# One pool of seven PSUM banks with planned places, and norms, top-4 weights and slots moved off VectorE, in a one-core transformer layer

## The chip, the core and the metric

The kernel runs on one core of a Trainium2 chip. The metric is the time of one execution on the device, in microseconds (us); three executions are shown. The engines: TensorE (PE; PEld is its weight load), VectorE (DVE), ScalarE (ACT), GpSimd (POOL), and SyncE (SP), which issues most transfers. Each works through a queue of its own in order and waits on semaphores that the others raise.

## What is computed

One layer over 4 batches of 1024 rows with 256 columns:

```python
h = layernorm(x) * (1 + ca) + sa
x = x + ga * attention(h)     # 16 query heads, 4 key/value heads, 128 wide, rotary, causal, head_scale, Wo
h = layernorm(x) * (1 + cb) + sb
x = x + gb * experts(h)       # router over 32 experts, softmax, top 4, weights divided by their sum,
                              # silu(h @ gate) * (h @ up) @ down
```

The six rows sa, ca, ga, sb, cb, gb come from a small product for each batch.

## The kernel before

It has three stages. A short first one (`prepare`) splits weights and makes the modulation rows. The attention stage (`attention`) is most of the time. The last stage gathers rows by expert, runs the experts and sums the four results of each row; the change alters there only the type and the pitch of the table of indices that it reads (`at_all`).

In the attention stage the unit is a tile `n` of 128 rows and one key/value head, 128 tiles in all (`TILES`), with 8 tiles (`T`) to a head and 32 (`NTILE`) to a batch. For a tile, PE computes the `scores` of four query heads (products in three terms, `three`, L534 to L536, and the causal mask, L593) into one or two PSUM banks, DVE takes the row maximum (`max`, L807), ACT the exponential (`exp`, L718). Then for each of up to 8 column blocks PE transposes the four probabilities (`turn`, L602), ACT copies the high part (`turned high`, L726), DVE subtracts to get the low part (`turned low`, L813), and PE multiplies with the values (`values`, into `o_ps`). `out high` and `out low` (L732, L824) do the same for the result, `out` multiplies by Wo and DVE adds it up (`sum`, L838 and L841). For each group of four tiles there are six projections (`project`), five of which pass through the rotary chain: ACT copy, two swap transfers on SP's queue, three POOL operations of 512 columns (`rot sin`, `rot sum`, `rot low`: L1010, L1017, L1023), one DVE operation (L801), one ACT cast (L709). `scores` waits for `rot low`.

Two further chains come once for each of the 32 row tiles, at the border between two batches. The first norm for the batch ahead: `stats` (DVE), `rstd` (POOL), `center` (DVE, L856), `turn z` (PE, L632), `shift` (DVE, two operations, L864), `shift high` (ACT, L738), `shift low` (POOL, L1054). The second norm and the router, once the last head of the batch has been added up: `add` (POOL, L1041, L1043), `stats2` (DVE), `rstd2` (POOL, L1062, L1064), `norm2` (DVE, L884, L887), `turn h` (PE, L640), `copy h` (ACT, L745), `logits` (PE), `top`, `hot`, `weights`, `slots` (DVE, L893 to L928), `weigh` (ACT, L752), `rank` (PE, L657, L658) and four `scatter` transfers that POOL issues (L1070). The last stage needs all the scatters and the stored rows `h2`.

The order on every engine is written by a planner (`plan`, with the steps, due times and costs in `jobs`, in units of 10 ns): it takes, again and again, the step that can begin first, with the earlier due time where two tie, and the result is fixed when the program is built. `scores` use four PSUM banks in a rotation of their own (`BANKS`, `banks_held`); all other PE results go around a ring of three banks (`NRING`), so that a fill waits for the reader of the third fill before it:

```python
if e == "PE" and kind in FILLING and len(fills) >= NRING:
    needs = needs + emptied(fills[-NRING])
```

## Time and profile before

| what | us |
|---|---|
| median of 3 executions (2399.54 to 2400.05) | 2399.62 |
| the profiled execution, whole | 2399.8 |
| its span, first to last instruction | 2397.6 |
| PE busy | 1992.7 |
| DVE busy | 1661.1 |
| ACT busy | 1153.4 |
| POOL busy | 1148.2 |

The span leaves out 2.2 us around the instructions. "Busy" is a sum over one engine; the engines overlap, so what bounds the kernel is read stretch by stretch. A matmul's end is modelled, so a PE that is busy for 99% may still lose a little between matmuls. PEclk is the granted TensorE clock as a share of 2.4 GHz.

### The profile page before, as it was taken

How to read it: one execution, taken by the hardware profiler on the slowest of the kernel's cores; microseconds unless marked ns; L12 is line 12 of the kernel's file. 1: busy time of each engine (PE TensorE's matmuls, PEld its weight loads, DVE VectorE, ACT ScalarE, POOL GpSimd, SP SyncE). 2: the span in 40 equal slices, each digit the busy share in tenths (PEclk: the TensorE clock that was granted, in tenths of full speed). 3: DMA queues.
4: the chain of work that ended last, by engine and by line, in shares of the span. 5: the costliest groups of instructions: out<-in, count | busy, mean ns of one | idle time of the engine just before them, and what ended most of it. 6: DMA issues, size and time to landing. Idle time of an engine off the chain costs nothing. (4 is left out here: it accounts for less than half of the span.)

```text
span 2397.6 us, 41188 instructions
## 1 busy us (share of the span) xinstructions
PE 1992.7 (83%) x11973; PEld 1670.7 (70%) x11974; DVE 1661.1 (69%) x3502; ACT 1153.4 (48%) x2699; POOL 1148.2 (48%) x1207
## 2 busy tenths in 40 slices
PE   4599999988999998899999988999998549998000
PEld 3488888777888887778888777888886447776000
DVE  4477777897777789877777887777778624433666
ACT  1256665555566564555566544565564224444000
POOL 0534343666233356644353666243345345553776
PEclk8699999999999999999999999999999879999555
DMA  8321221223121213121221212121213165556443
GB/s 307 91 65 30 66 76 23 89 49 91 27 71 23 71 41 97 28 86 32 67 76 23 80 40 69 50 68 26 67 36 87 48 164 163 162 162 152 147 144 116
DMA packets 131875, 198.24 MB, mean 83 GB/s; under 512 B 43156, under 2 KB 94228, under 8 KB 126744
## 3 DMA queue, kind: packets, MB, share of 16 engines
q1 hardware_dynamic: 90760, 127.84, 18.7%
q0 software_dynamic: 17920, 37.84, 6.2%
q10 hardware_dynamic: 23024, 30.41, 4.0%
q8 instruction: 91, 1.49, 0.3%
q14 instruction: 80, 0.66, 0.1%
HBM read 109.43 MB, written 44.65 MB: 64 GB/s over the span
## 5 line engine op out<-in xcount | busy, mean ns | idle before, releaser
L718 ACT ACTIVATE room_probs<-s_ps,negmax 128x896 f32<-128x896 f32 (+7 forms) x512 | 380.8, 745 | 268.3 <-DVE negmax L807 265.0
L1010 POOL TENSOR_TENSOR room_plain<-room_plain 128x512 f32<-128x512 f32 x160 | 206.7, 1292 | 582.5 <-DMA room_plain<-room_plain 580.6
L813 DVE TENSOR_TENSOR pt<-ring,pt 128x512 fp32r<-128x512 f32 x576 | 388.4, 685 | 117.8 <-ACT pt L726 115.3
L726 ACT CAST pt<-ring 128x512 fp32r<-128x512 f32 x576 | 332.6, 588 | 220.1 <-PE ring L602 119.8
L807 DVE TENSOR_REDUCE negmax<-s_ps 128x1 f32<-128x896 f32 (+7 forms) x512 | 379.0, 750 | 50.7 <-PE s_ps L593 48.7
L602 PE MATMUL ring<-ident_sb,room_probs 128*128 128x128 f32 x2304 | 334.3, 277 | 9.5 <-DVE ysum L841 4.5
L534 PE MATMUL s_ps<-kbuf,qbuf 128*128 128x512 f32 (+3 forms) x768 | 294.4, 383 | 27.1 <-POOL qbuf L1023 19.9
L602 PEld LDWEIGHTS ring<-ident_sb,room_probs 128*128 128x128 f32 x2304 | 269.6, 142 | 48.8 <-DVE ysum L841 11.5
L534 PE MATMUL o_ps<-pt,vbuf 128*128 128x512 f32 x576 | 258.5, 449 | 19.1 <-DVE pt L813 18.1
L536 PE MATMUL s_ps<-kbuf,qbuf 128*128 128x512 f32 (+3 forms) x768 | 268.0, 349 | 0.0
L535 PE MATMUL s_ps<-kbuf,qbuf 128*128 128x512 f32 (+3 forms) x768 | 267.1, 348 | 0.0
L841 DVE SCALAR_TENSOR_TENSOR ysum<-ring,rrow,ysum 128x256 f32<-128x256 f32 x480 | 231.2, 482 | 24.1 <-PE ring L536 5.2
L536 PE MATMUL o_ps<-pt,vbuf 128*128 128x512 f32 x576 | 228.2, 396 | 0.0
L535 PE MATMUL o_ps<-pt,vbuf 128*128 128x512 f32 x576 | 227.6, 395 | 0.0
L1017 POOL TENSOR_TENSOR rot<-rot,room_plain 128x512 f32<-128x512 f32 x160 | 206.4, 1290 | 12.9
L1399 POOL DMA_INDIRECT xg<-h,ids x160 | 151.2, 945 | 122.2 <-PE bank L1423 48.9
L1023 POOL TENSOR_TENSOR qbuf<-rot,qbuf 128x512 fp32r<-128x512 f32 x128 | 164.2, 1283 | 67.2 <-ACT qbuf L709 67.1
L1070 POOL DMA_INDIRECT idtab<-tok,slot_all x128 | 126.3, 987 | 127.3 <-DVE runsum L928 95.4
L534 PEld LDWEIGHTS s_ps<-kbuf,qbuf 128*128 128x128 f32 x768 | 148.0, 193 | 52.7 <-POOL qbuf L1023 29.7
L801 DVE TENSOR_TENSOR rot<-ring,room_plain 128x512 f32<-128x512 f32 x160 | 110.2, 689 | 92.9 <-ACT room_plain L701 92.9
L534 PE MATMUL ring<-wobuf,o_r 128*128 128x256 f32 x512 | 156.4, 305 | 17.0 <-DVE pt L813 8.7
L1487 DVE TENSOR_TENSOR act_out<-bank,sig 128x96 f32<-128x96 f32 x160 | 41.3, 258 | 179.4 <-ACT sig L1464 174.4
(187 smaller groups left out, 4555.2 us busy)
## 6 DMA issues: line engine op xcount, KB each, us to landing
room_plain<-room_plain SPq DMA_DIRECT2D x320, 128.0 KB, 2.3
wbuf<-wsplit SPq DMA_DIRECT2D x15, 1536.0 KB, 7.0
ydram<-y ACTq DMA_DIRECT2D x80, 256.0 KB, 2.6
wobuf<-wosplit SPq DMA_DIRECT2D x15, 1024.0 KB, 9.5
room_plain<-in_L_attn_x_dram SPq DMA_DIRECT2D x8, 512.0 KB, 4.2
xagain<-in_L_attn_x_dram SPq DMA_DIRECT2D x32, 128.0 KB, 2.3
h<-hrow SPq DMA_DIRECT2D x32, 128.0 KB, 1.8
x<-ysum SPq DMA_DIRECT2D x8, 512.0 KB, 4.2
```

The source lines that it names most:

```text
L534: pe.matmul(out, a(0), w(0), start=start, stop=False)
L535: pe.matmul(out, a(0), w(1), start=False, stop=False)
L536: return pe.matmul(out, a(1), w(0), start=False, stop=stop)
L602: last = pe.transpose(into[:, h * P:(h + 1) * P], turned_from(n, h, j * P, (j + 1) * P), ident_sb[:])
L718: act.activation(turned_from(n, h, 0, w), scored(s, 0, w), ACT.Exp, bias=negmax[:, s % 8:s % 8 + 1], scale=1.0, accum_out=lsum[:, n % 4, h ...
L726: act.copy(pt[:, a % 2, 0, :], bank("turn", n, j)).then_inc(pthi_done, 1)
L807: dve.tensor_reduce(negmax[:, s % 8:s % 8 + 1], scored(s, 0, w), AX_X, ALU.max, negate=True).then_inc(max_done, 1)
L813: dve.tensor_tensor(pt[:, a % 2, 1, :], bank("turn", n, j), f32(pt[:, a % 2, 0, :]), ALU.subtract).then_inc(pt_emptied, 1)
L841: dve.scalar_tensor_tensor(out=t, in0=y, scalar=r, in1=t, op0=ALU.mult, op1=ALU.add).then_inc(sum_done, 1)
L1010: pool.tensor_tensor(swapped[:, r % 2, :], swapped[:, r % 2, :], sin_sb[:, c * CW:(c + 1) * CW], ALU.mult).then_inc(sin_done, 1)
L1017: pool.tensor_tensor(rot[:, r % 2, :], rot[:, r % 2, :], swapped[:, r % 2, :], ALU.add).then_inc(rot_done, 1)
L1023: pool.tensor_tensor(rot_dest(p, unit, 1), rot[:, r % 2, :], f32(rot_dest(p, unit, 0)), ALU.subtract).then_inc(rotlo_done, 1)
```

## The change

**PSUM.** Seven banks form one tensor `banks`. `plan` now picks the place of each fill as well: `vacant` looks through the banks that a step may use and takes the one whose last reader is done first. `scores` may use banks 0 to 3, in fixed pairs where they need two; every other fill may use all seven, with 0.2 us (`BORROW`) held against the first four. In the finished plan 446 of the 1152 other fills stand in a bank of the first four, and of the 512 `scores` 223 have at least one fill of another kind as the one that they must wait for. Before, `scores` waited for `exp` alone. The number of semaphore waits on PE is the same in both programs (1461).

**Norms.** `center`, `shift` and `norm2` become ACT operations with a pointer for scale and one for bias (`Identity`); POOL makes the bias, with two operations more in `rstd` and two more in `rstd2`. The second modulation leaves `norm2`: `copy h` applies it in the transposed form, two ACT operations of 128 columns for one copy of 256, and `shift2` on POOL, two operations of 256 columns, applies it to the rows that are stored. `store h` waits for `shift2`.

**Top 4 and slots.** The index goes straight into `at_all`; `diff` is replaced by a negated maximum on ACT and a bias in the exponential; the division by the sum is done once for all tiles after the stage. The base of each expert's slots is added by a third matmul in `rank`; one addition and one cast fall away.

```diff
-NRING, NPT = 3, 2
+NPT, BORROW = 2, 20
 HOP, LEAD = 4, 400
...
-            add("DVE", ("center", b, t), key, 32, [("rstd", b, t // CH), later(at, *z_free)])
+            add("ACT", ("center", b, t), key, 33, [("rstd", b, t // CH), later(at, *z_free)])
             add("PE", ("turn z", b, t), key, 24, [("center", b, t), later(at, *hf_free), ht_free])
-            add("DVE", ("shift", b, t), key, 64, [("turn z", b, t), later(at, *hf_free)])
+            add("ACT", ("shift", b, t), key, 50, [("turn z", b, t), later(at, *hf_free)])
             add("ACT", ("shift high", b, t), key, 31, [("shift", b, t), ht_free])
             add("POOL", ("shift low", b, t), key, 70, [("shift high", b, t)])
-        add("SP", ("mod", b), BEGIN[tile(T // 2)] - 500, 90, [later(b, "norm2", b - 1, T - 1)], 150)
+        add("SP", ("mod", b), BEGIN[tile(T // 2)] - 500, 90, [later(b, "shift2", b - 1, T - 1)], 150)
...
             add("DVE", ("stats2", b, t), key, 55, [("add", n), later(at >= 2, "norm2", *two)])
-            add("POOL", ("rstd2", b, t), key, 160, [("stats2", b, t)])
-            add("DVE", ("norm2", b, t), key, 80, [("rstd2", b, t), ("mod", b), later(at >= 2, "store h", *two), later(at >= 2, "turn h", *two)])
-            add("SP", ("store h", b, t), key, 30, [("norm2", b, t)], 180)
+            add("POOL", ("rstd2", b, t), key, 130, [("stats2", b, t)])
+            add("ACT", ("norm2", b, t), key, 33, [("rstd2", b, t), later(at >= 2, "store h", *two), later(at >= 2, "turn h", *two)])
             add("PE", ("turn h", b, t), lazy, 24, [("norm2", b, t), later(at, "logits", *one)])
-            add("ACT", ("copy h", b, t), lazy, 30, [("turn h", b, t)])
-            add("PE", ("logits", b, t), lazy, 60, [("copy h", b, t), later(at, "weights", *one), later(at, "slots", *one)])
-            add("DVE", ("top", b, t), lazy, 90, [("logits", b, t)])
-            add("DVE", ("hot", b, t), lazy, 80, [("top", b, t)])
-            add("ACT", ("weigh", b, t), lazy, 30, [("top", b, t)])
-            add("DVE", ("weights", b, t), lazy, 30, [("weigh", b, t)])
-            add("PE", ("rank", b, t), lazy, 20, [("hot", b, t)])
-            add("DVE", ("slots", b, t), lazy, 110, [("rank", b, t)])
+            add("ACT", ("copy h", b, t), lazy, 50, [("turn h", b, t)])
+            add("POOL", ("shift2", b, t), lazy, 150, [("turn h", b, t), ("mod", b)])
+            add("SP", ("store h", b, t), lazy, 30, [("shift2", b, t)], 180)
+            add("PE", ("logits", b, t), lazy, 60, [("copy h", b, t), later(at, "weigh", *one), later(at, "slots", *one)])
+            add("DVE", ("top", b, t), lazy, 80, [("logits", b, t)])
+            add("DVE", ("hot", b, t), lazy, 75, [("top", b, t)])
+            add("ACT", ("weigh", b, t), lazy, 65, [("top", b, t)])
+            add("PE", ("rank", b, t), lazy, 25, [("hot", b, t)])
+            add("DVE", ("slots", b, t), lazy, 80, [("rank", b, t)])
             for j in range(TOPK):
                 add("POOL", ("scatter", b, t, j), lazy, 126, [("slots", b, t)])
...
-            free = banks_held(s)
             add("PE", ("scores", n, h), key, score_work(n),
-                [("rot low", "K", unit), ("rot low", f"Q{h}", unit), later(free is not None, "exp", (free or 0) // G, (free or 0) % G)])
+                [("rot low", "K", unit), ("rot low", f"Q{h}", unit)])
...
+    if kind == "scores":
+        return [("exp", *which)]
...
-FILLING = ("turn z", "turn h", "logits", "rank", "turn", "out", "project")
+FILLING = ("scores", "turn z", "turn h", "logits", "rank", "turn", "out", "project")
+SCORED, BANKS = 4, 7
+
+
+def places(what):
+
+    if what[0] != "scores":
+        return [(bank,) for bank in range(BANKS - 1, -1, -1)]
+    wide = what[1] % T >= T // 2
+    return [(0, 1), (2, 3)] if wide else [(bank,) for bank in range(SCORED)]
...
+    last, where, before = [None] * BANKS, {}, {}
+
+    def vacant(what):
+
+        found = None
+        for place in places(what):
+            held = [need for bank in place if last[bank] for need in emptied(last[bank])]
+            if all(need in done for need in held):
+                ready = max([0] + [done[need] + HOP for need in held])
+                due = ready + BORROW * (what[0] != "scores" and place[0] < SCORED)
+                if found is None or due < found[0]:
+                    found = due, ready, place
+        return found and found[1:]
+
...
-                if e == "PE" and kind in FILLING and len(fills) >= NRING:
-                    needs = needs + emptied(fills[-NRING])
                 if all(need in done for need in needs):
-                    ready = max([free[e]] + [done[need] + HOP for need in needs])
+                    ready, place = max([free[e]] + [done[need] + HOP for need in needs]), None
+                    if e == "PE" and kind in FILLING:
+                        found = vacant(what)
+                        if not found:
+                            continue
+                        ready, place = max(ready, found[0]), found[1]
...
+        if place:
+            where[what] = place
+            before[what] = {last[bank] for bank in place if last[bank]}
+            for bank in place:
+                last[bank] = what
...
+ORDER, PLACE, BEFORE, _ = plan()
...
             def store_h(b, t):
-                sp.wait_ge(norm_steps, 2 * (b * T + t + 1))
+                sp.wait_ge(shift_steps, 2 * (b * T + t + 1))
                 sp.dma_start(h2[b, t * P:(t + 1) * P, :], hrow[:, t % 2]).then_inc(h_stored[t % 2], 16)
...
                 bank_free("rank", b, t)
                 into = bank("rank", b, t)[:, 0:E]
                 pe.matmul(into, ones[:], runsum[:], start=True, stop=False)
+                pe.matmul(into, ones[:], ebase_b[:], start=False, stop=False)
                 pe.matmul(into, tri_sb[:], mask[:], start=False, stop=True).then_inc(rank_filled, 1)
...
+            def center(b, t):
+                act.wait_ge(rstd_done, b * 2 + t // CH + 1)
+                if b * T + t:
+                    act.wait_ge(zt_filled, b * T + t)
+                act.activation(z[:], xacc[:, t, :], ACT.Identity, bias=rstd[:, 2, t:t + 1], scale=rstd[:, 1, t:t + 1]).then_inc(z_done, 1)
+
+            def shift(b, t):
+                act.wait_ge(zt_filled, b * T + t + 1)
+                if b * T + t:
+                    act.wait_ge(hlo_done, b * T + t)
+                for k in range(KD):
+                    last = act.activation(hf[:, k, :], bank("turn z", b, t)[:, k * P:(k + 1) * P], ACT.Identity,
+                                          bias=modp[:, 0, k, b:b + 1], scale=modp[:, 1, k, b:b + 1])
+                last.then_inc(zt_emptied, 1)
...
+            def norm2(b, t):
+                at = b * T + t
+                act.wait_ge(rstd2_done, at + 1)
+                if at >= 2:
+                    act.wait_ge(h_stored[t % 2], 16 * (at // 2))
+                    act.wait_ge(h_turned, at - 1)
+                act.activation(hrow[:, t % 2], ysum[:, t, :], ACT.Identity, bias=rstd2[:, t % 2, 3:4], scale=rstd2[:, t % 2, 1:2]).then_inc(norm_done, 1)
+
             def copy_h(b, t):
                 at = b * T + t
                 act.wait_ge(h_turned, at + 1)
                 if at:
                     act.wait_ge(logits_filled, at)
-                act.copy(hcol[:].rearrange("p k c -> p (k c)"), bank("turn h", b, t)[:, 0:D]).then_inc(h_copied, 1)
+                for k in range(KD):
+                    last = act.activation(hcol[:, k, :], bank("turn h", b, t)[:, k * P:(k + 1) * P], ACT.Identity,
+                                          bias=modp[:, 3, k, b:b + 1], scale=modp[:, 4, k, b:b + 1])
+                last.then_inc(h_copied, 1)
 
             def weigh(b, t):
                 at = b * T + t
-                act.wait_ge(top_steps, 4 * (at + 1))
-                if at:
-                    act.wait_ge(weight_steps, 2 * at)
-                act.activation(e4[:], diff[:], ACT.Exp, accum_out=esum[:, 0:1]).then_inc(weighed, 1)
+                act.wait_ge(top_steps, 3 * at + 2)
+                act.activation(negtop[:], top[:, 0:1], ACT.Copy, scale=-1.0).then_inc(weighed, 1)
+                act.wait_ge(weighed, 2 * at + 1)
+                act.activation(w4_all[:, at, :], top[:, 0:TOPK], ACT.Exp, bias=negtop[:], accum_out=esum[:, at:at + 1]).then_inc(weighed, 1)
...
             def find_top(b, t):
                 at = b * T + t
                 dve.wait_ge(logits_filled, at + 1)
                 dve.tensor_copy(logits[:], bank("logits", b, t)[:, 0:E]).then_inc(top_steps, 1)
-                dve.wait_ge(top_steps, 4 * at + 1)
+                dve.wait_ge(top_steps, 3 * at + 1)
+                if at:
+                    dve.wait_ge(weighed, 2 * at)
                 dve.max(top[:], logits[:]).then_inc(top_steps, 1)
-                dve.wait_ge(top_steps, 4 * at + 2)
-                dve.max_index(top_at[:], top[:], logits[:]).then_inc(top_steps, 1)
-                dve.tensor_scalar(diff[:], top[:, 0:TOPK], top[:, 0:1], None, ALU.subtract).then_inc(top_steps, 1)
+                dve.wait_ge(top_steps, 3 * at + 2)
+                dve.max_index(at_all[:, at, :], top[:], logits[:]).then_inc(top_steps, 1)
...
             def set_slots(b, t):
                 at = b * T + t
                 dve.wait_ge(rank_filled, at + 1)
-                dve.tensor_tensor(slot[:], bank("rank", b, t)[:, 0:E], ebase_sb[:], ALU.add).then_inc(slot_steps, 1)
-                dve.wait_ge(slot_steps, 5 * at + 1)
-                dve.tensor_tensor(slots[:], hot[:], slot[:].rearrange("p (o e) -> p o e", o=1).broadcast_to([P, TOPK, E]),
+                dve.tensor_tensor(slots[:], hot[:], bank("rank", b, t)[:, 0:E].rearrange("p (o e) -> p o e", o=1).broadcast_to([P, TOPK, E]),
                                   ALU.mult).then_inc(slot_steps, 1)
-                dve.wait_ge(slot_steps, 5 * at + 2)
-                dve.tensor_reduce(slot_f[:], slots[:], AX_X, ALU.add).then_inc(slot_steps, 1)
-                dve.wait_ge(slot_steps, 5 * at + 3)
-                dve.tensor_copy(slot_all[:, at, :], slot_f[:]).then_inc(slot_steps, 1)
+                dve.wait_ge(slot_steps, 3 * at + 1)
+                with nc.allow_low_precision(reason="one term of the sum is not zero, and it is a whole number below 2 ** 24"):
+                    dve.tensor_reduce(slot_all[:, at, :], slots[:], AX_X, ALU.add).then_inc(slot_steps, 1)
...
+            dve.wait_ge(weighed, 2 * B * T)
+            placed(dve.reciprocal(esum[:], esum[:]))
+            w = w4_all[:, 0:B * T, :]
+            placed(dve.tensor_tensor(w, w, esum[:].rearrange("p (t o) -> p t o", o=1).broadcast_to([P, B * T, TOPK]), ALU.mult))
...
-                pool.tensor_tensor(rstd2[:, t % 2, 1:2], rstd2[:, t % 2, 0:1], mhalf[:, 0:1], ALU.pow).then_inc(rstd2_steps, 1)
+                    pool.wait_ge(norm_done, at - 1)
+                r = rstd2[:, t % 2]
+                pool.tensor_tensor(r[:, 0:1], mv2[:, t % 2, 1:2], eps[:, 0:1], ALU.add).then_inc(rstd2_steps, 1)
+                pool.tensor_tensor(r[:, 2:3], mv2[:, t % 2, 0:1], minus[:, 0:1], ALU.mult).then_inc(rstd2_steps, 1)
+                pool.wait_ge(rstd2_steps, 3 * at + 2)
+                pool.tensor_tensor(r[:, 1:2], r[:, 0:1], mhalf[:, 0:1], ALU.pow).then_inc(rstd2_steps, 1)
+                pool.wait_ge(rstd2_steps, 3 * at + 3)
+                pool.tensor_tensor(r[:, 3:4], r[:, 2:3], r[:, 1:2], ALU.mult).then_inc(rstd2_done, 1)
+
+            def shift2(b, t):
+                at = b * T + t
+                pool.wait_ge(h_turned, at + 1)
+                pool.wait_ge(row_mod_loaded, 48 * (b + 1))
+                pool.tensor_tensor(hrow[:, t % 2], hrow[:, t % 2], mod[:, 1, :], ALU.mult).then_inc(shift_steps, 1)
+                pool.wait_ge(shift_steps, 2 * at + 1)
+                pool.tensor_tensor(hrow[:, t % 2], hrow[:, t % 2], mod[:, 0, :], ALU.add).then_inc(shift_steps, 1)
 
...```

Two places of the built order. On DVE, the top-4 part of the fourth row tile of batch 0. Names: `top`, `hot`, `slots` are the router's, `pt` the probabilities' low part, `negmax` the row maximum, `ysum` the output sums. Before:

```order
L893 COPY logits<-ring 128x32
L895 MAX top<-logits 128x8
L897 MAX_INDEX top_at<-top,logits 128x8
L898 TENSOR_SCALAR diff<-top 128x4
L813 TENSOR_TENSOR pt<-ring,pt 128x512
L903 CAST at_all<-top_at 128x4
L905 TENSOR_TENSOR hot<-at_all,iota_sb 128x128
L908 TENSOR_REDUCE mask<-hot 128x32
L913 RECIPROCAL esum<-esum 128x1
L915 TENSOR_SCALAR w_all<-e,esum 128x4
```

Now:

```order
L901 COPY logits<-banks 128x32
L905 MAX top<-logits 128x8
L907 MAX_INDEX at_all<-top,logits 128x8
L880 SCALAR_TENSOR_TENSOR ysum<-banks,rrow,ysum 128x256 x2
L912 TENSOR_TENSOR hot<-at_all,iota_sb 128x128
L915 TENSOR_REDUCE mask<-hot 128x32
```

Four of DVE's small operations are gone from this piece (L898, L903, L913, L915 of before), and other work stands between the index and `hot`.

On POOL, the end of the attention stage, from the scatters of the last but one row tile; `ysum` is `add`, `rstd` is `rstd2`, `idtab` a scatter, `hrow` is `shift2`. Before:

```order
L1070 DMA idtab<-tok,slot_all 131072x1 x8
L1041 TENSOR_TENSOR ysum<-ysum,mod 128x256
L1043 TENSOR_TENSOR ysum<-ysum,xagain 128x256
L1062 TENSOR_TENSOR rstd<-mv,eps 128x1
L1064 TENSOR_TENSOR rstd<-rstd,mhalf 128x1
L1070 DMA idtab<-tok,slot_all 131072x1 x4
```

Now:

```order
L1034 TENSOR_TENSOR ysum<-ysum,mod 128x256
L1036 TENSOR_TENSOR ysum<-ysum,xagain 128x256
L1078 DMA idtab<-tok,slot_all 131072x1 x4
L1059 TENSOR_TENSOR rstd<-mv,eps 128x1
L1060 TENSOR_TENSOR rstd<-mv,minus 128x1
L1062 TENSOR_TENSOR rstd<-rstd,mhalf 128x1
L1064 TENSOR_TENSOR rstd<-rstd 128x1
L1070 TENSOR_TENSOR hrow<-hrow,mod 128x256
L1072 TENSOR_TENSOR hrow<-hrow,mod 128x256
L1078 DMA idtab<-tok,slot_all 131072x1 x4
```

The last `add` has moved ahead of the four scatters of the tile before; the last `rstd2` still stands behind them, and `shift2` stands ahead of the last scatters.

## Rows read from the trace of the kernel before

**Rows 1.** Busy time of each engine by stretch (us, number of instructions), granted clock, DMA

```profile
core 0: us, PE busy (x) PEld busy (x) DVE busy (x) ACT busy (x) POOL busy (x), PEclk, DMA share, GB/s
440.00:600.00 160.00, 139.23 (x819) 113.84 (x818) 139.05 (x336) 80.53 (x185) 107.55 (x122) 0.97 0.29 80
620.00:880.00 260.00, 258.98 (x1599) 219.41 (x1599) 192.35 (x332) 155.70 (x330) 100.39 (x98) 1.00 0.17 46
900.00:1060.00 160.00, 138.06 (x830) 114.69 (x829) 137.91 (x330) 79.70 (x184) 98.57 (x111) 0.97 0.28 76
1340.00:1500.00 160.00, 139.74 (x825) 114.39 (x823) 135.46 (x319) 80.60 (x188) 105.65 (x118) 0.97 0.26 71
1795.00:1905.00 110.00, 83.33 (x484) 68.00 (x482) 86.82 (x221) 45.53 (x102) 54.74 (x68) 0.94 0.20 53
```

**Rows 2.** PE's waits, 440 to 600: who, total us, times, longest

```profile
PE s_ps L534 <- POOL qbuf L1023: 3.5, 5, 1.2
...
PE s_ps L534 <- ACT room_probs L718: 1.7, 4, 0.7
```

**Rows 3.** PE's waits, 900 to 1060

```profile
PE s_ps L534 <- POOL qbuf L1023: 3.7, 4, 1.6
...
PE s_ps L534 <- ACT room_probs L718: 0.9, 2, 0.7
```

**Rows 4.** PE's waits, 1340 to 1500

```profile
PE s_ps L534 <- POOL qbuf L1023: 3.8, 4, 1.3
...
PE s_ps L534 <- ACT room_probs L718: 1.0, 2, 0.8
```

**Rows 5.** Groups of DVE by line, whole run: busy us, mean ns | idle before

```profile
L856 DVE TENSOR_SCALAR z<-room_plain,mv,rstd 128x256 f32<-128x256 f32 x32 | 24.7, 771 | 2.8 <-PE ring L632 2.8
...
L864 DVE TENSOR_SCALAR hf<-ring,modp 128x128 f32<-128x128 f32 x64 | 23.1, 403 | 6.3 <-POOL ht L1054 3.5 <-PE ring L632 2.8
...
L887 DVE SCALAR_TENSOR_TENSOR hrow<-hrow,rstd,mod 128x256 f32<-128x256 f32 x32 | 21.8, 680 | 1.1
L884 DVE SCALAR_TENSOR_TENSOR hrow<-ysum,mv,mod 128x256 f32<-128x256 f32 x32 | 21.5, 671 | 1.0 <-POOL rstd L1064 1.0
...
L898 DVE TENSOR_SCALAR diff<-top 128x4 f32<-128x4 f32 x32 | 14.5, 454 | 0.0
...
L915 DVE TENSOR_SCALAR w_all<-e,esum 128x4 f32<-128x4 f32 x32 | 13.8, 431 | 1.1
...
L903 DVE CAST at_all<-top_at 128x4 f32<-128x4 uint32 x32 | 9.1, 284 | 0.1
...
L927 DVE CAST slot_all<-slot_f 128x4 uint32<-128x4 f32 x32 | 8.1, 255 | 1.1
...
L920 DVE TENSOR_TENSOR slot<-ring,ebase_sb 128x32 f32<-128x32 f32 x32 | 5.8, 181 | 1.2 <-PE ring L658 1.2
...
L913 DVE RECIPROCAL esum<-esum 128x1 f32<-128x1 f32 x32 | 4.9, 153 | 0.3
```

**Rows 6.** Groups of PE and POOL by line, whole run

```profile
L1062 POOL TENSOR_TENSOR rstd<-mv,eps 128x1 f32<-128x1 f32 x32 | 6.2, 195 | 14.9 <-DVE mv L874 14.8
...
L657 PE MATMUL ring<-runsum,ones 128*128 128x32 bf16 x32 | 5.9, 185 | 13.7 <-DVE pt L813 6.4 <-DVE mask L908 5.3 <-DVE ysum L841 2.0
```

**Rows 7.** Groups of ACT and POOL, shapes kept apart, whole run

```profile
L718 ACT ACTIVATE room_probs<-s_ps,negmax 128x256 f32<-128x256 f32 x64 | 30.3, 476 | 21.9 <-DVE negmax L807 21.8
...
L718 ACT ACTIVATE room_probs<-s_ps,negmax 128x128 f32<-128x128 f32 x64 | 23.6, 368 | 20.4 <-DVE negmax L807 19.0
...
L745 ACT COPY hcol<-ring 128x256 f32<-128x256 f32 x32 | 12.0, 376 | 23.4 <-PE ring L640 23.4
```

**Rows 8.** Timeline of POOL at the stage's end: start us, us

```profile
1903.92 0.96 POOL L1070 DMA_INDIRECT idtab<-tok,slot_all  x1 [0.30 <-issue]
1904.90 0.73 POOL L1041 TENSOR_TENSOR ysum<-ysum,mod 128x256 f32<-128x256 f32 x1
1905.72 0.72 POOL L1043 TENSOR_TENSOR ysum<-ysum,xagain 128x256 f32<-128x256 f32 x1
```

**Rows 9.** Timeline of DVE there

```profile
1899.32 1.00 DVE L841 SCALAR_TENSOR_TENSOR ysum<-ring,rrow,ysum 128x256 f32<-128x256 f32 x2
```

193 lines of the change are left out of this document (70 added, 123 removed).

## The prediction, made before the change was run

> **What bounds the kernel now.** I read the busy time of each engine by stretch first, because a share over the whole span mixes stages. In the middle of a batch, 620 to 880, PE is busy for 258.98 of 260 us and DVE for 192.35, 74% of PE's time [rows 1]: PE bounds it, and no other engine is near. At the border between two batches, where the norms and the router come on top, PE is busy for only 139.23, 138.06 and 139.74 us of 160, and DVE for 139.05, 137.91 and 135.46 [rows 1]. There two engines in fixed orders have the same load, and each waits for the other. The reader is to see that PE's time without work lies at these three borders, 20.8, 21.9 and 20.3 us, and in the last stretch, 1795 to 1905, 26.7 us.
>
> Then PE's waits say for whom. POOL (the end of the rotary chain) and ACT (the exponential) hold it for 3.5 and 1.7 us at the first border, 3.7 and 0.9 at the second, 3.8 and 1.0 at the third [rows 2, 3, 4]. What is left is DVE's, in a dozen small entries: 20.8 - 5.2 = 15.6, 21.9 - 4.6 = 17.3, 20.3 - 4.8 = 15.5, together 48.4 us. The clock adds something that these waits do not hold: it was granted at 0.97 over each border and at 1.00 in the middle of a batch [rows 1]; it falls to the lower level of 1.2 GHz after PE has waited. (1 - 0.97) x 160 = 4.8 us each, 14.4 us together.
>
> **What leaves DVE.** The ten groups that go are 24.7 + 23.1 + 21.8 + 21.5 + 14.5 + 13.8 + 9.1 + 8.1 + 5.8 + 4.9 = 147.3 us [rows 5], 36.8 us for each batch, nearly all at its border. DVE's work at a border becomes 139.05 - 36.8 = 102.2 us beside 139.2 us of PE: 73%, the share of the middle of a batch, where PE waits for 1.0 us in 260. So I take all 48.4 us of DVE's waits as gone, and with them the lower clock, 14.4 us: **62.8 us**. Bounds: none of it, if the waits come from the order of the steps and not from the load; and for the other end the rate of matmuls, 1599 in 260 us or 6.15 per us in the middle, by which the 819, 830 and 825 of the borders would take 133.2, 135.0 and 134.1 us, 77.7 us less than 480.
>
> **The last stretch**, 1795 to 1905, has no batch behind it. DVE's last sum ends at 1899.32 + 1.00 = 1900.3, and the last `add` begins at 1904.90, behind a scatter that began at 1903.92 [rows 8, 9]: 4.6 us of POOL's queue. In the new order `add` stands ahead of those four scatters, but the `rstd2` that it leads to stands behind them, so I give this stall 0: `add` is no longer late, `rstd2` is next. Of the other 26.7 - 4.6 = 22.1 us the borders' share of DVE's waits, 48.4 in 480 or 10%, would be 11 us of 110; I take **10 us**. Bounds 0 and 22. After the last sum, `rstd2` is two operations longer (2 x 0.195 [rows 6]) and `norm2` is one of 0.476 [rows 7] for two whose mean is 0.671 and 0.680 [rows 5]; I take 0. `shift2` stands between `turn h` and the last scatters, but they wait for top, hot, rank and slots on DVE anyway, which is longer than its 1.45 us; if not, it costs 1.45 once.
>
> **What is added.**
> - PE: one matmul more in each of 32 `rank` steps. A like one shows 0.185 us [rows 6], 5.9 us if nothing overlapped, 0 if all did. PE is the bound, matmuls overlap in part: minus 3.
> - ACT: by the nearest rows, the exponential with a pointer as bias, 256 columns take 0.476 us and 128 take 0.368; the copy that falls away took 0.376 [rows 7]. A tile costs `center` and `norm2` 0.95, `shift` 0.74, `copy h` 0.74 - 0.38, the negated maximum at most 0.37: 2.4 us, 19.4 us for a batch. ACT's 80.53 becomes 100 of about 140 us, 71%: covered by the 60 us in which it stands idle, and without that cover it would cost its own 19.4.
> - POOL: `shift2` is two operations like `add`'s, 0.73 + 0.72 us [rows 8], and `rstd2` two more of 0.195 [rows 6]: 1.84 us for a tile, 14.7 for a batch. POOL's 107.55 becomes 122 of about 140 us, 88%, now the fullest engine beside PE. Behind each `shift2` in its queue stand rotary steps and scatters, and `scores` waits for the rotary chain. At a load of 107.55 in 160 PE waited 3.5 us for it [rows 2]. I take 2 us more for each border, minus 6; bounds 0 and 3 x 14.7 = 44.
> - SP: `store h` now waits for `shift2`, and swaps stand behind it in the queue; it moves no more bytes. This is part of POOL's term.
> - The start: `center` and `shift` on ACT are about 0.1 us slower in a chain of four tiles, and `rstd` is two operations longer: minus 1.
> - The pool of banks in the middle of a batch: PE can get back 1.0 us in 260, some 5 in the stage. I take 0. The division by the sum after the stage is two operations of DVE off every wait: 0.
>
> One rule speaks against moving this to ACT. The copy of 256 columns took 0.376 us and the exponential, with one pointer operand, 0.476 [rows 7]. The Trainium skill, "ScalarE: Activation LUTs", section "What ACT_TABLE_LOAD costs", gives about 93 ns for each such operand; the trace agrees for the first, 100 ns, and has no operation with two. By it the six `Identity` operations of a tile would take 0.56 us more, 18 us in all four batches, and if all of that lay on the path the sum would be 2355.
>
> **Sum** against the profiled execution's 2399.8: 62.8 + 10 - 3 - 6 - 1 = 62.8 us less, **2337**. The median shown, 2399.62, lies 0.2 below that execution, which changes nothing. About 0.2%, 5 us, is what a measurement of this kernel can tell from no change.
>
> **Rivals.**
> 1. *POOL becomes the bound at the borders.* The same DVE work goes, but every `shift2` and longer `rstd2` lies in front of the rotary chain: 44 us instead of 6, and 5.9 for `rank`: 62.8 + 10 - 5.9 - 44 - 1 = 21.9 less, **2378**. For it: 122 us of work for 140, 32 scatters of 0.96 us with a gap of 0.30 before each [rows 8], which are not in the busy time. Against: POOL stood idle for 52 us of the border.
> 2. *Everything is recovered.* The borders run at the middle's rate, 77.7, and the last stretch gives 15: 77.7 + 15 - 3 - 1 = 89 less, **2311**. For it: PE shows busy where it waits for less than a matmul's modelled end. Against: the load of POOL.
> 3. *Slower.* The borrowed banks tie PE to DVE where it was free. 223 of 512 `scores` now wait for a fill of another kind, whose reader is mostly DVE's `turned low`, where before they waited for `exp` alone. If each stood 0.4 us behind one more operation in DVE's queue, this would cost 89 us and, with the sum's gain of 62.8, make 2337 + 89 = **2426**; it decides from 62.8 / 223 = 0.28 us each. For it: an order that is planned with costs in steps of 10 ns is only as good as these. Against: 74% load of DVE in the middle, and the bank chosen is the one free first.
> 4. *It does not do what it says:* the waits at the borders are the order's, not the load's, and come back under other names: within 5 us of **2400**.
>
> **How the numbers follow.** Forecast 0.62, rival 1 0.16, rival 2 0.11, rival 3 0.07, rival 4 0.04. The forecast's own range is 2315 to 2360. The range reaches from below rival 2 to past rival 1, **2300 to 2380**; rivals 3 and 4 and the outer tails are left out, near 0.2. Faster by over 0.2%: 0.62 + 0.16 + 0.11, less a little for rival 1's tail, 0.88; within 0.2%: 0.04; slower 0.08.
>
> **What would show it.** DVE busy in the attention stage lower by about 147 us, its load at a border near 73%. PE's idle time in the three borders under 6 us each and its clock there at 0.99 or 1.00. POOL's share at a border near 85%, and PE's waits for the rotary chain 5 to 6 us a border (rival 1: 15 or more). In the middle of a batch PE busy 99% as before; if it is below 97%, with `scores` behind DVE's `pt`, rival 3 is right. `center` near 0.48 us, `shift2` near 0.73 per operation. The last stage begins about 60 us earlier and takes as long as before. I am wrong in the main step if DVE's work has fallen as said and PE's idle time at the borders has not.

## The result and the profile after

The changed kernel takes 2325.38 us (median of 4 runs, 2320.34 to 2326.3) beside 2399.84 us for the kernel before on the same chip: the ratio is 0.968, 95% interval 0.9661 to 0.97. Its profiled execution, the shortest of the four, took 2320.34 us, the span 2318.5 us. Forecast were 2337 us, with a range of 2300 to 2380.

Busy time by stretch comes first, as [rows 1] before. The five stretches stand where the same work now lies: first border, middle of a batch, second and third border, last stretch.

```profile
core 0: us, PE busy (x) PEld busy (x) DVE busy (x) ACT busy (x) POOL busy (x), PEclk, DMA share, GB/s
420.00:580.00 160.00, 155.34 (x989) 130.68 (x987) 130.28 (x298) 110.40 (x272) 131.10 (x170) 1.00 0.31 87
600.00:860.00 260.00, 257.88 (x1599) 219.78 (x1597) 186.89 (x320) 156.77 (x339) 100.13 (x97) 1.00 0.18 47
880.00:1040.00 160.00, 155.02 (x982) 131.38 (x980) 127.44 (x283) 104.90 (x244) 123.65 (x158) 1.00 0.32 83
1300.00:1440.00 140.00, 130.85 (x826) 109.21 (x825) 112.52 (x243) 92.80 (x221) 118.22 (x151) 1.00 0.33 86
1730.00:1820.00 90.00, 80.52 (x494) 65.58 (x492) 71.72 (x164) 53.93 (x123) 63.44 (x95) 1.00 0.24 70
```

In 160 us of the first border TensorE now issues 989 matmuls where it issued 819 [rows 1], is busy for 155.3 us, and its clock is granted in full; in the middle of a batch 260 us hold 1599 matmuls, as before. What is left of TensorE's waits, at the first border (the first fence) and at the third (the second), answers to [rows 2, 4]:

```profile
PE banks L542 <- ACT room_probs L725: 1.1, 1, 1.1
PE banks L608 <- ACT room_probs L725: 1.1, 1, 1.1
PE banks L653 <- ACT hcol L776: 0.9, 1, 0.9
PE o_ps L542 <- DVE pt L852: 0.5, 2, 0.3
...
```

```profile
PE banks L646 <- ACT hrow L768: 2.5, 1, 2.5
PE banks L663 <- DVE mask L915: 1.9, 1, 1.9
PE banks L542 <- POOL qbuf L1016: 1.4, 1, 1.4
...
```

The wait for the rotary chain on POOL, 3.5 us at the first border before [rows 2], is not there any more. At the third border 1.4 us of it are left. VectorE is no longer the one mostly waited for; at the first border ScalarE is, for about 3 us.

The groups of instructions that the change moved or lengthened (busy us, mean ns, idle before) show what the operations cost on their new engines:

```profile
L752 ACT ACTIVATE hf<-banks,modp 128x128 f32<-128x128 f32 x64 | 26.1, 464 | 4.6 <-PE banks L638 3.2 <-POOL ht L1050 1.2
L1070 POOL TENSOR_TENSOR hrow<-hrow,mod 128x256 f32<-128x256 f32 x32 | 23.5, 734 | 4.4 <-PE banks L646 4.4
L745 ACT ACTIVATE z<-room_plain,rstd 128x256 f32<-128x256 f32 x32 | 19.7, 616 | 20.3 <-POOL rstd L1046 19.4 <-PE banks L638 0.8
L768 ACT ACTIVATE hrow<-ysum,rstd 128x256 f32<-128x256 f32 x32 | 19.3, 604 | 18.9 <-POOL rstd L1064 18.9
...
L664 PE MATMUL banks<-ebase_b,ones 128*128 128x32 bf16 x32 | 5.7, 177 | 0.0
L912 DVE TENSOR_TENSOR hot<-at_all,iota_sb 128x128 f32<-128x128 uint32 x32 | 19.1, 598 | 0.3
```

**Where the time went.** The program's rows give a ruler: row tile n (0 to 127, 32 for each batch) ends its `values` with the last of 3 x (n mod 8 + 1) matmuls into `o_ps`. The time from one such end to another, read from each profiled execution, in us:

```
stretch                      before  changed   change
start of the run, to tile 23  420.2    429.6     +9.4
border 1, tile 23 to 39       244.7    219.4    -25.3
middle,   39 to 55            205.5    206.7     +1.2
border 2, 55 to 71            244.6    219.5    -25.1
middle,   71 to 87            206.8    207.2     +0.4
border 3, 87 to 103           244.5    223.3    -21.2
middle,   103 to 119          207.2    205.5     -1.7
last stretch, 119 to 127      120.5    104.2    -16.3
tile 127 to the last scatter   25.2     24.1     -1.1
scatter to the first gather    25.4     25.1     -0.3
gather to the end             453.0    453.8     +0.8
```

Borders 71.6 us, last stretch 16.3, start minus 9.4, the rest about nothing. This table is the yardstick of all that follows. It is coarser than its decimals: a second profile of the changed kernel, on another chip, has 674.3 us for its three borders where this one has 662.2. So a difference of some 10 us between single profiled executions on different chips shows nothing by itself.

### The profile page after: what moved, and what is told of

It reads as the page before. It is cut to its first block and busy times, and to the rows that moved or that the text cites. A ratio compares the mean times of both kernels' runs of the same rounds, so it can differ in the third digit from the quotient of the medians.

```text
span 2318.5 us, 41239 instructions
## 1 busy us (share of the span) xinstructions
PE 1962.5 (85%) x12005; PEld 1660.5 (72%) x12006; DVE 1536.3 (66%) x3154; ACT 1212.8 (52%) x2891; POOL 1202.4 (52%) x1351
## 5 line engine op out<-in xcount | busy, mean ns | idle before, releaser
L1003 POOL TENSOR_TENSOR room_plain<-room_plain 128x512 f32<-128x512 f32 x160 | 206.5, 1291 | 580.8 <-DMA room_plain<-room_plain 580.6
L725 ACT ACTIVATE room_probs<-banks,negmax 128x896 f32<-128x896 f32 (+7 forms) x512 | 379.7, 743 | 202.9 <-DVE negmax L846 201.6
L852 DVE TENSOR_TENSOR pt<-banks,pt 128x512 fp32r<-128x512 f32 x576 | 388.0, 685 | 124.6 <-ACT pt L733 121.0
L846 DVE TENSOR_REDUCE negmax<-banks 128x1 f32<-128x896 f32 (+7 forms) x512 | 378.9, 751 | 80.0 <-PE banks L599 74.6
L733 ACT CAST pt<-banks 128x512 fp32r<-128x512 f32 x576 | 331.7, 589 | 189.0 <-PE o_ps L544 102.8
L608 PE MATMUL banks<-ident_sb,room_probs 128*128 128x128 f32 x2304 | 314.2, 273 | 3.1 <-ACT room_probs L725 2.9
L542 PE MATMUL banks<-kbuf,qbuf 128*128 128x512 f32 (+3 forms) x768 | 281.0, 366 | 18.6 <-POOL qbuf L1016 13.2
L608 PEld LDWEIGHTS banks<-ident_sb,room_probs 128*128 128x128 f32 x2304 | 265.2, 141 | 33.3 <-ACT room_probs L725 4.4
L542 PE MATMUL o_ps<-pt,vbuf 128*128 128x512 f32 x576 | 257.8, 448 | 14.9 <-DVE pt L852 13.8
L544 PE MATMUL banks<-kbuf,qbuf 128*128 128x512 f32 (+3 forms) x768 | 265.6, 346 | 0.0
L543 PE MATMUL banks<-kbuf,qbuf 128*128 128x512 f32 (+3 forms) x768 | 265.5, 346 | 0.0
L880 DVE SCALAR_TENSOR_TENSOR ysum<-banks,rrow,ysum 128x256 f32<-128x256 f32 x480 | 231.1, 481 | 20.8 <-PE banks L544 2.6
L1010 POOL TENSOR_TENSOR rot<-rot,room_plain 128x512 f32<-128x512 f32 x160 | 205.7, 1286 | 14.4
L1016 POOL TENSOR_TENSOR qbuf<-rot,qbuf 128x512 fp32r<-128x512 f32 x128 | 165.1, 1289 | 61.6 <-ACT qbuf L716 61.6
L542 PEld LDWEIGHTS banks<-kbuf,qbuf 128*128 128x128 f32 x768 | 146.8, 191 | 45.2 <-POOL qbuf L1016 17.0
L1561 POOL DMA_INDIRECT yg<-ydram,pos x128 | 129.3, 1010 | 66.9 <-DVE pos L1570 35.2
L543 PEld LDWEIGHTS banks<-kbuf,qbuf 128*128 128x128 f32 x768 | 146.4, 191 | 20.1
```

Source lines behind the costliest of these rows:

```text
L542: pe.matmul(out, a(0), w(0), start=start, stop=False)
L543: pe.matmul(out, a(0), w(1), start=False, stop=False)
L544: return pe.matmul(out, a(1), w(0), start=False, stop=stop)
L608: last = pe.transpose(into[:, h * P:(h + 1) * P], turned_from(n, h, j * P, (j + 1) * P), ident_sb[:])
L725: act.activation(turned_from(n, h, 0, w), scored(s, 0, w), ACT.Exp, bias=negmax[:, s % 8:s % 8 + 1], scale=1.0, accum_out=lsum[:, n % 4, h ...
L733: act.copy(pt[:, a % 2, 0, :], bank("turn", n, j)).then_inc(pthi_done, 1)
```

## The experiments

Twelve kernels ran, in three sets; each set shares its runs of the kernel before, and only ratios are compared across sets: the median of before was 2403.86, 2399.89 and 2414.21 us on them. Stretches are from single profiled executions.

**What made the gain: the work or the banks?** The first kernel keeps all of the change's operations but gives the banks as before it (three in a ring, four in rotation for `scores`).

```diff
...
     if what[0] != "scores":
-        return [(bank,) for bank in range(BANKS - 1, -1, -1)]
-    wide = what[1] % T >= T // 2
-    return [(0, 1), (2, 3)] if wide else [(bank,) for bank in range(SCORED)]
+        return [(SCORED + fills % (BANKS - SCORED),)]
+    return [ROTATION[what]]
```

> The operations as in the changed kernel (nothing more on VectorE than there), but the banks as before it: a ring of three for the fills other than scores, four for the scores in a fixed rotation. Load theory (the borders were bound by VectorE, and what was taken off VectorE is the gain): 2330 to 2345 us, at most 20 us above the changed kernel, VectorE's wait in front of TensorE gone at the three borders. Bank theory (TensorE waited because its ring turned too slowly; the planned pool is the gain): 2385 to 2400 us, near the kernel before. Between the two, about 2360 us: each part needs the other.

Measured: 2362.32 us, ratio 0.9819 (0.9776 to 0.9862), 1.8% of the 3.2 to 3.4%. That is the case named between the two theories, in which each part needs the other. The second kernel does the opposite: the operations of before with the planned pool of seven banks.

> The seven banks in one pool with the planner's choice, but every operation on the engine that had it before. Load theory: 2390 to 2405 us, as before, since VectorE still has 139 us of work in 160 us at a border and TensorE waits for it at the same places. Bank theory: 2340 to 2365 us. If the work and the banks add without touching each other, this run's gain and the gain of the operations alone sum to the 74 us of the whole change.

Measured: 2385.94 us, ratio 0.9928 (0.9903 to 0.9953), 0.7%: below the range of the load theory, above that of the bank theory. The third keeps the work and the free choice (also that of the `scores` among their four), but no fill may borrow a bank of the scores.

```diff
-        return [(bank,) for bank in range(BANKS - 1, -1, -1)]
+        return [(bank,) for bank in range(BANKS - 1, SCORED - 1, -1)]
```

> The changed kernel, but a fill that is not scores may take banks 4 to 6 only: the choice among free banks stays, borrowing a bank of the scores goes (446 of 1152 such fills borrow in the changed kernel). The fixed ring and rotation cost 37 us against the pool. If the cost lay in the order in which banks are given (the ring hands out the bank filled longest ago even where another is empty), most of it is kept here: 2320 to 2335 us. If seven banks are what matters: 2340 to 2360 us, with TensorE's waits at the borders back as with the fixed ring.

Measured: 2348.85 us, ratio 0.9789 (0.9772 to 0.9806), in the range of "seven banks are what matters", though the wait that it named for this (the fixed ring's) did not come back: the rows have 5.4 us of `o_ps` waiting for VectorE's `pt`. By the ruler:

```
                       before  ring, new work  3 free banks, new work  pool, old work  changed
three borders           733.8           709.9                   681.9           720.5    662.2
three middles           619.5           617.1                   620.6           618.5    619.4
last stretch            120.5           105.6                   111.6           115.1    104.2
```

At the borders the lighter VectorE alone gives 23.9 us and the pool alone 13.3, together 71.6: each needs the other. The whole times say the same, but less of it: 1.8% and 0.7% for the parts and 3.2% for both leave 0.7%, about 16 us, that only the two together give, where the borders of the single profiles leave 34.4. "The pool" is here the choice of banks with the order that the planner then finds, since each of these edits changes both.

Over the lighter work, borrowing is shown: without it the ratio is 0.9789 (0.9772 to 0.9806), with it 0.968 (0.9661 to 0.97). The table puts 19.7 us of that at the borders and 7.4 in the last stretch. The table's 28.0 us for choosing the free bank instead of taking turns are not confirmed by the whole times, whose intervals, 0.9776 to 0.9862 and 0.9772 to 0.9806, overlap. In the last stretch the new work with the ring has nearly all of the gain.

Border 1 shows why the sum is more than the parts. What follows are the rows of busy times over it (us; busy time and count of TensorE, its weight load, VectorE, ScalarE and POOL; granted clock, DMA share, GB/s). The kernel before:

```profile
420.00:665.00 245.00, 223.90 (x1341) 185.67 (x1340) 201.40 (x446) 130.51 (x291) 135.90 (x150) 0.98 0.23 63
```

The ring with the new work, and one of TensorE's waits there:

```profile
426.00:661.00 235.00, 221.06 (x1352) 185.13 (x1351) 174.30 (x362) 144.81 (x334) 149.95 (x187) 0.98 0.25 65
```

```profile
PE banks L678 <- DVE pt L867: 3.7, 3, 2.7
...
```

The pool with the old work, and the changed kernel:

```profile
420.00:660.00 240.00, 220.08 (x1341) 184.62 (x1340) 205.92 (x444) 128.69 (x292) 135.98 (x151) 0.98 0.23 64
```

```profile
430.00:649.00 219.00, 213.71 (x1348) 181.01 (x1347) 171.05 (x362) 142.33 (x331) 149.16 (x186) 1.00 0.25 70
```

With the ring, VectorE has 174 us of work in 235, 74%, and TensorE still idles for 13.9 us where it idles for 5.3 in the changed kernel. L678 is a small fill of the router; it waits at the bank that the ring gives it next until `pt` is read out of it, whatever other bank is empty. These 8.6 us are half of the 16 by which the stretch is longer. The other 7.4 us are TensorE's own busy time for nearly the same matmuls, 221.06 against 213.71. The mean clock of 0.98 against 1.00 explains some 5 of them, (1 - 0.98) x 235; the rest is open. So a few waits cost twice: in themselves, and in the clock after them.

**Is it VectorE's load?** Idle reductions on VectorE were added to the changed kernel, two tied to each turned row tile and two to each second statistics where a border lies, 96 in all. The planner sees their cost.

```diff
+            for i in range(2 * (b > 0)):
+                add("DVE", ("extra", b, t, 0, i), key, 109, [("turn z", b, t)])
...
+            for i in range(2 * (b < B - 1)):
+                add("DVE", ("extra", b, t, 1, i), key, 109, [("stats2", b, t)])
...
+                elif step == "extra":
+                    dve.tensor_reduce(extra[:, i:i + 1], cos_sb, AX_X, ALU.max)
```

> The changed kernel with four idle VectorE reductions (128x1024 to 128x1, 1.1 to 1.2 us each) planned into each row tile where a border lies: 96 of them, some 110 us, 37 us for each of the three borders, about what the change took off VectorE there; nothing but VectorE's time is different (the planner sees their cost). Load theory: 45 to 70 us of the gain go, 2370 to 2395 us, and TensorE waits for VectorE at the three borders again. Theory that the gain comes from the new order and banks and not from VectorE's load: no more than 15 us over the changed kernel, 2325 to 2340 us.

Measured: 2405.05 us, ratio 1.0005 (0.999 to 1.0021): the whole gain gone, past the load theory's own range. But VectorE's timeline says that this run is a poor test:

```profile
568.55 20.34 DVE L955 TENSOR_REDUCE extra<-room_plain 128x1 f32<-128x1024 f32 x18
...
```

Both sorts of reduction stood in one queue of the plan, so that 18 of them piled up at each border and TensorE waited 18.1 us behind them at once. With a queue for each sort none stand more than three in a row:

> As the first kernel with idle reductions, but those tied to the turned rows and those tied to the second statistics are separate queues of the plan, so that none stand more than three in a row (there 18 in a row stood at each border, and TensorE waited 18 us behind them). Same load: 96 reductions, 110 us, 37 us a border, none in the first batch's start and none in the last stretch. Load theory: still 40 to 70 us over the changed kernel, 2365 to 2395 us, in many waits of TensorE for VectorE of 1 to 3 us; the last stretch (from 1711 to 1815 us in the changed kernel) as short as there. Theory that the block alone cost the time: 2320 to 2345 us.

Measured: 2372.07 us, ratio 0.9886 (0.9869 to 0.9902), within the range of the load theory. The group of the reductions; the busy times of border 1; TensorE's longest waits in it:

```profile
L955 DVE TENSOR_REDUCE extra<-room_plain 128x1 f32<-128x1024 f32 x96 | 112.4, 1208 | 0.0
```

```profile
426.00:660.00 234.00, 218.08 (x1330) 182.97 (x1330) 200.58 (x390) 142.28 (x330) 147.82 (x185) 0.98 0.23 66
```

```profile
PE banks L669 <- DVE pt L858: 4.6, 1, 4.6
PE o_ps L548 <- DVE pt L858: 4.3, 6, 1.3
```

The three borders take 706.5 us, 44.3 more than in the changed kernel. By the trace 78 of the 96 reductions begin there; the other 18 begin ahead of them, 12 of these in the middles of batches, which take 11.1 us more (630.5 for 619.4). The last stretch, which has none of them, takes 103.5 (104.2). Nothing but VectorE's time was added, and the time rose where it was added: the load is a cause. By the whole times, 0.9886 against 0.968, some 49 us are lost for 112.4 us of idle work, a little under half a us for each. The order of the other steps moves with such an edit too, and no run holds it still. The first run shows what the same amount costs when a plan bunches it.

**Does POOL cost anything at the borders?**

```diff
-                pool.tensor_tensor(hrow[:, t % 2], hrow[:, t % 2], mod[:, 1, :], ALU.mult)
+                pool.tensor_tensor(hrow[:, t % 2, 0:1], hrow[:, t % 2, 0:1], mod[:, 1, 0:1], ALU.mult)
```

(the addition likewise, and the planner's cost 45 for 150)

> The changed kernel with the two GpSimd operations of the second modulation on one column of 256 (it leaves out that modulation of the stored rows): some 1.4 us less for each of 32 row tiles, 45 us off GpSimd. Forecast's term (GpSimd's added work costs 6 us at the borders): 2315 to 2322 us, 3 to 8 us under the changed kernel. GpSimd is the bound at the borders: 15 us or more under it. Theory that TensorE is at its floor there: within 3 us of it, but for the end of the last stretch.

Measured: 2327.34 us, ratio 0.97 (0.9683 to 0.9716): nothing gained. The borders take 223.7, 223.6 and 222.1 us (219.4, 219.5, 223.3 in the changed kernel). This kernel leaves out the second modulation of all but one column of the stored rows, and POOL is busy for 33.6 us less (1168.8 for 1202.4). That buys no time: nothing is seen of the term of 6 us.

**Why does the run start late?** Center and shift of batch 0 go back to VectorE, the other batches stay.

```diff
-            add("ACT", ("center", b, t), key, 33, [("rstd", b, t // CH), later(at, *z_free)])
+            add("ACT" if b else "DVE", ("center", b, t), key, 33, [("rstd", b, t // CH), later(at, *z_free)])
...
```

> The changed kernel with center and shift of batch 0 on VectorE again (eight row tiles; the other batches as changed). The first batch starts 8 to 9 us later in the changed kernel than before it. Theory that the longer path of a row tile through ScalarE (center 0.62 us and two shift parts of 0.46 us for some 0.4 and 0.3 us on VectorE) feeds the projections of the first batch late: 4 to 9 us less than the changed kernel, 2313 to 2320 us, the wait of project K 1 at about 111 us goes back to that of before. Theory that POOL's new order alone (two rotary parts ahead of the low shift of row tile (0,7)) delays it: the start stays within 2 us of the changed kernel. A third: VectorE is the busier engine at the start, and the time rises by up to 5 us.

Measured: 2325.15 us, ratio 0.9688 (0.9648 to 0.9728), above the 2313 to 2320 us of the first theory. The start is back (419.8 us to tile 23, 420.2 before), yet the whole is no shorter: the middle of the third batch and the third border together take 437.0 against 430.5 us, and the last stretch 107.5 against 104.2. All engines' orders come from one plan; the edit reordered what follows. What made the start late is in POOL's timeline, the low parts of row tiles (0,5), (0,6) and (0,7), in the kernel before and in the changed one (there with ScalarE's high part of (0,5) ahead):

```profile
96.88 0.78 POOL L1054 TENSOR_TENSOR ht<-hf,ht 128x256 fp32r<-128x256 f32 x1
...
101.29 0.73 POOL L1054 TENSOR_TENSOR ht<-hf,ht 128x256 fp32r<-128x256 f32 x1
...
105.67 0.73 POOL L1054 TENSOR_TENSOR ht<-hf,ht 128x256 fp32r<-128x256 f32 x1
```

```profile
95.22 0.41 ACT L760 CAST ht<-hf 128x256 fp32r<-128x256 f32 x1
...
97.61 1.26 POOL L1003 TENSOR_TENSOR room_plain<-room_plain 128x512 f32<-128x512 f32 x1
98.83 1.26 POOL L1016 TENSOR_TENSOR qbuf<-rot,qbuf 128x512 fp32r<-128x512 f32 x1
100.05 1.27 POOL L1010 TENSOR_TENSOR rot<-rot,room_plain 128x512 f32<-128x512 f32 x1
101.28 0.73 POOL L1050 TENSOR_TENSOR ht<-hf,ht 128x256 fp32r<-128x256 f32 x1
...
106.47 0.72 POOL L1050 TENSOR_TENSOR ht<-hf,ht 128x256 fp32r<-128x256 f32 x1
...
111.08 0.72 POOL L1050 TENSOR_TENSOR ht<-hf,ht 128x256 fp32r<-128x256 f32 x1
```

TensorE's longest wait from 85 to 135 us, before and after:

```profile
PE s_ps L534 <- POOL qbuf L1023: 4.2, 2, 4.0
```

```profile
PE banks L542 <- POOL qbuf L1016: 10.7, 2, 6.2
```

ScalarE has (0,5)'s high part done at 95.63, but its low part starts at 101.28: three rotary operations of 1.27 us stand before it in POOL's queue, which did not stand there before; the later row tiles follow 5.2 and 5.4 us late, until TensorE, at the second projection of K and then at the scores, waits 10.7 us where it waited 4.2. With its smaller waits it stands for 12.0 us from 85 to 135 us, where it stood for 8.6. Then the clock: over 100 to 130 us it was granted at 0.67, 0.50 and 0.76, where before it was 0.52, 1.00 and 1.00. That is 0.59 x 10 = 5.9 us of full speed less; with the 3.4 us of waits it makes up the 9.4 us, and the clock is the larger part. The operation on ScalarE ahead of the first late one on POOL is hardly late: (0,5)'s high part ends at 95.63 for 95.06 + 0.41 = 95.47 before. This speaks for the plan's new order on POOL as the cause. It is not shown alone: the run with center and shift on VectorE also has the old order on POOL back, and shows only that the two together are the cause.

**The end, and a kernel that might beat both.** The edit for the start together with one for the end of the stage: the scatters of row tile (3,6) wait in the plan for `rstd2` of (3,7), and the second shift of (3,7) for the last scatters.

```diff
-                add("POOL", ("scatter", b, t, j), lazy, 126, [("slots", b, t)])
+                add("POOL", ("scatter", b, t, j), lazy, 126, [("slots", b, t), later((b, t) == (B - 1, T - 2), "rstd2", b, t + 1)])
```

> Center and shift of batch 0 on VectorE (which gave the start 8.5 us, but let the order change so that as much was lost in the third border and the last), and the last two row tiles' work on GpSimd reordered: rstd2 of row tile (3,7) ahead of the four scatters of (3,6), its second shift behind the last scatters. Expected at the end: the last scatter comes 4 to 6 us sooner behind the last values matmul (24.1 us there in the changed kernel). In all 2310 to 2322 us if the loss at the later borders repeats, 2305 to 2312 if it was chance of that one order.

Measured: 2321.26 us, ratio 0.9677 (0.9657 to 0.9697), within the range for the case that the later loss repeats, and not apart from the change. From tile 127 to the last scatter it takes 19.7 us (24.1), but from there to the first gather 27.5 (25.1). Four kernels on one more chip followed it up, the changed kernel itself among them:

> The changed kernel unaltered, as the yardstick on this chip for the three beside it, which differ from it by less than one per cent: 2325 us, within 4.

Measured: 2333.35 us, ratio 0.9661 (0.9647 to 0.9675).

> The changed kernel with one edit in the plan: the scatters of row tile (3,6) come behind rstd2 of (3,7). In the changed kernel those four scatters stand 4.3 us in front of rstd2, which was ready; so the last scatter and the start of the next part come 4 us sooner, 2321 us. In the run before this one the second shift of (3,7) was also moved behind the last scatters, and of 4.4 us gained at the last scatter only 2 were left at the first gather; theory: the store of that shift's row tile gates the gathers, and left in its place nothing is given back. If the next part waits for something else (the tables that VectorE makes from the last counts): no more than 2 us.

Measured: 2332.7 us, ratio 0.966 (0.9643 to 0.9677): no gain. The last scatter comes 20.3 us after tile 127, the first gather another 29.4 us later, 49.7 in all against 49.8 beside it. What takes the time is in the timeline of the queues, the last store of `h` (SyncE) and the expert weights (ScalarE), and in SyncE's wait for the store. In the changed kernel (its first execution):

```profile
1832.11 0.32 SPq L496 DMA_DIRECT2D h<-hrow  x1
1833.18 0.33 ACTq L822 DMA_DIRECT2D room_probs<-in_gate_up_dram  x1
1833.55 1.66 ACTq L822 DMA_DIRECT2D room_probs<-in_gate_up_dram  x3
```

```profile
SPq L534 <- DMA h<-hrow: 1.4, 1, 1.4
```

and with `rstd2` ahead:

```profile
1843.11 0.34 ACTq L822 DMA_DIRECT2D room_probs<-in_gate_up_dram  x1
1843.48 2.45 ACTq L822 DMA_DIRECT2D room_probs<-in_gate_up_dram  x3
1846.02 0.32 SPq L496 DMA_DIRECT2D h<-hrow  x1
```

```profile
SPq L534 <- DMA h<-hrow: 9.1, 1, 9.1
```

The store used to be issued before the four weight loads of 768 KB; now these come first, and the store's landing is waited for 9.1 us instead of 1.4. The four scatters of (3,6) that went behind `rstd2` now stand ahead of the second shift, so that the store was not left in its place after all.

Yet the theory that the store gates the gathers does not hold. At the end of the stage all engines meet (L298), and SyncE, with its store landed, still waits there for the others (the profile names TensorE's queue); first the changed kernel, then the one with `rstd2` ahead:

```profile
SPq L298 <- PEq L298: 12.4, 1, 12.4
```

```profile
SPq L298 <- PEq L298: 5.5, 1, 5.5
```

In the second, the trace has the store landed at 1855.5 us, but POOL done with waiting for its scatters only at 1859.7 and ScalarE with waiting for the weight loads at 1859.8; then all go on. In the changed kernel these two came at 1844.9 and 1843.6, the store at 1833.8. From the end of the last scatter's issue to the meeting it is 10.3 us for 6.0, and that is where the 4 us are given back. The weight loads took a median of 11.1 us to land for 6.7. That the scatters and the store, now under way beside them, slow them is likely and not shown.

> That edit and center and shift of batch 0 on VectorE. If the start's 8.5 us are again lost in the third border and the last, 2320 us; if they stay, 2312 us.

Measured: 2336.41 us, ratio 0.9688 (0.967 to 0.9707). The start again gains 7 us by tile 23, and 5.6 of them are still there at tile 127 in the profiled execution; the medians do not show them.

> Both edits, and the planner told what the operations on ScalarE really take (center and norm2 52 for 33, shift and copy h 84 for 50, in its units of 10 ns; the trace shows 0.60 and 2 times 0.46 us). The rows of the third border show TensorE waiting 2.5 and 4.6 us for norm2 and 1.9 us more at the values. Theory that the plan hands TensorE a turned row too early because it thinks norm2 and copy h shorter: 5 to 10 us under the kernel beside it, some 2308 to 2315 us. Otherwise within 4 us either way, since any such edit also shuffles the order.

Measured: 2327.06 us, ratio 0.965 (0.963 to 0.9669), 9 us under the kernel that lacks only the costs, and the two intervals do not meet (0.9669 and 0.967), though single executions of the two overlap. At the third border TensorE's wait for `norm2`, 6.2 us there, is not among those over 0.4 us any more, and the border takes 218.3 us for 227.8. This agrees with the theory on the costs; but the edit moves the rest of the order as well, and 9 us is little more than such moves make, so it is not shown. It is not the 2308 to 2315 us expected, since its neighbour did not have the start's gain either, and the last stretch takes 109.1 us for 106.5. Beside the changed kernel itself (0.9647 to 0.9675) it is 6 us shorter, and there the intervals overlap: no version was found that is measurably faster than the change.

## Why the prediction was right, and where it was not

The forecast of 2337 us lies 12 us above the 2325 measured. Against the profiled execution the borders were forecast too small by about 17 us and the last stretch by 7, and the late start by 8; that the third miss took back a third of the other two is luck.

- **The borders**, 62.8 less 6 for POOL and some of 3 for `rank`, 55 or so: measured 71.6. That VectorE's load makes TensorE wait there, and that the clock follows the waits, is confirmed by the 44.3 us that idle work brings back, and by the clock of 1.00 at all three borders. But "I take all 48.4 us of DVE's waits as gone" names only half of the cause: with the same light VectorE and the old banks 23.9 us go. The pool was weighed for the middle of a batch alone, at 0, which is right there; at the borders it is what turns the lighter load into time. This is the step that failed, though the total hides it. Of the signs named, TensorE's idle time is under 6 us at two borders (4.7 and 5.0 of 160) and 9.2 of 140 at the third, and VectorE's load is 84% of TensorE's at the first, not 73%.
- **VectorE's work** was to fall by 147.3 us, 36.8 at a border; the page has 1661.1 before and 1536.3 after, 124.8, and the rows of border 1 have 201.4 and 171.05, 30.4. Two causes have nearly all of it: the group of `hot` grew from 353 to 598 ns (7.8 us; last section), and durations of groups overlap: those of before add up to 1775.5 us for 1661.1 busy, so that a sum of them overstates busy time by 7%.
- **The last stretch**, 10: measured 16.3 and 1.1 more at its end. That the stall of 4.6 us would only move to `rstd2` held: it starts at 1827.85, 4.3 us after its statistics were done, behind four scatters.
- **POOL**, minus 6: nothing, by the run with the small second shift. Its load is 82% at the first border, where near 85% was foreseen, but TensorE's waits for the rotary chain, foreseen at 5 to 6 us a border, are 0, 0 and 1.4 in the windows: here the load of an engine that TensorE hardly waits for cost nothing. `shift2` takes 0.734 and 0.732 us, `rank`'s added matmul 0.177, as the rows had them.
- **ScalarE** was priced from rows at 2.4 us a row tile; the two norms took 0.604 and 0.616 us for 0.476, `shift` and `copy h` 2 x 0.464. The rule named in the prediction held at 128 columns: the Trainium skill, "ScalarE: Activation LUTs", section "What ACT_TABLE_LOAD costs", has about 93 ns for each pointer operand, and 0.368 + 0.093 = 0.461 is what the 128-column operations with two pointers took, 0.464. At 256 columns it fell short, 0.476 + 0.093 = 0.569 for the 0.604 and 0.616 measured. It cost no 18 us, as ScalarE is covered: busy for 110.4 of 160 us.
- **The start**, minus 1: measured minus 9.4. The two added operations and 0.1 us a tile were counted; that the plan, with other costs, puts three rotary operations ahead of a low part, and that the clock then stays down longer, was not looked for.
- **Middle of a batch and the last stage**, 0: 619.5 and 619.4 us, 453.0 and 453.8. Rival 3 (223 scores tied to VectorE) did not happen; its price per score was a guess that no row bore out. Rival 1 is refuted by the same run as POOL's term. Rival 4 is refuted by the idle reductions in one direction, and half right in the other: VectorE's load alone is only a third of the borders' gain in the profiles. Rival 2's 77.7 us for the borders was nearest to their 71.6; the late start took most of the rest.

What stays open: whether the 8 us of the start are lost by chance of the order or by a rule (two kernels lost most of them between tile 71 and the end, a third kept them in its profile but not in its median), and why the last stretch needs the pool so much less than the borders do.

## What to carry to other kernels

Where two engines in fixed orders are level, what taking load off one is worth can hang on the buffers between them: try load and buffers together, since here either alone showed a third and a fifth of the gain at the borders. In a planned order, read what an edit does to every queue at the very start and end, and check in the timeline that added idle work is really spread before concluding from it. Before pulling one transfer's producer earlier, look which other transfers will then be under way with it, and which engine comes last where all meet: the one with the longest new wait need not be it.
